# Part of the matrix loads issued from ScalarE's queue instead of SyncE's, in an 8-core heat-kernel and layernorm program

## The chip, the cores and the metric

The program runs on the 8 cores of one Trainium2 chip, each with its own 512 of 4096 rows of the result; the cores don't talk to each other. The metric is device time in microseconds of the slowest core, lower is better. All times below are microseconds (us) unless they say ns.

## The reference

`x` is 4096 x 128, `adj` 4096 x 4096 (few of its entries are not zero, but it is treated as dense), `evals` has 4096 entries, `t` one; all are f32.

```
x_spec = einsum('nk,nc->kc', adj, x)          # first product: over all rows of adj
coefs  = exp(-evals * max(t, 1e-8))[:, None]
h      = einsum('nk,kc->nc', adj, coefs * x_spec)   # second product
out    = layernorm(x + h)                     # over the 128 columns
```

Every core needs the whole first product (all of adj, 64 MiB in f32) and its own 512 rows of the second.

## The kernel before, in words

**Tiles and blocks.** adj comes to a core in 64 loads of 1 MiB (128 partitions x 2048 f32), in blocks of columns: nine blocks, 256, seven times 512, and 256 columns wide, of 4, 8, ..., 8, 4 loads. A load is split in chunks of 1024 columns: load 0 has three chunks, load n (1 to 62) the chunks 2n+1 and 2n+2, the last load four small ones; 131 in all. Each f32 value is written as a sum of two fp32r numbers, so that TensorE can multiply at its fp32r rate: ScalarE writes the high part `a_hi` (L359, a copy that rounds), VectorE the low part `a_lo` = raw - a_hi (L434). For each chunk TensorE does three products into `y_ps`: x_hi x a_hi, x_lo x a_hi (L514, L515), x_hi x a_lo (L518).

**The ring.** Loads go to `raw`, a ring of RAW = 10 places of 1 MiB. The list ARRIVALS has 67 entries in the order in which they are needed: the 64 loads, and three "turned" pieces (the core's own rows of blocks 6, 7 and 8, transposed on the host). Entry `at` goes to place `at % 10`; it may be issued when the load that had that place is used up. Four pieces of x are issued among the first loads (ahead of both halves of load 0, and of loads 2 and 3), and the places 8 and 9 hold x itself first, so those two loads wait until x is split (L305).

**Who issues.** All of ARRIVALS is issued by SyncE, in order, by one loop:

```
if gone == "turned":
    sp.wait_ge(at_lo_ready, FIRST_KT[left + 1])
else:
    sp.wait_ge(a_lo_ready, CHUNKS_THROUGH[left])
    b = block_of_load(left)
    if left == own_load(b) and b not in GIVEN:
        sp.wait_ge(turned, turned_through(FIRST_KT[b + 1] - 1))
```

The first wait (L310) is for the place of a turned piece, the second (L313) for VectorE's a_lo of the last chunk of the load that leaves, the third (L316) for TensorE's transposes out of it: each block has one "own" load with the core's own 512 rows, which TensorE transposes (L539) for the second product. As SyncE works in order, one wait holds up all later loads. ScalarE's queue carries evals and t at the start (L344, L345) and half of the output at the end.

**Order of the engines.** All engines follow one plan in chunks. ScalarE and VectorE run their loop over `c` with `h = c + 4` and split chunk h in it; TensorE multiplies chunk c. `split_high(h)` on ScalarE waits for the load and, as a_hi and a_lo are rings of SPLIT = 7 chunks, until TensorE is done with chunk h - 7. In the same loop ScalarE also evicts the transposes (L369), copies y out of PSUM (L376) and splits the scaled spectrum (L383); TensorE's second product (L556, L557, L560) and its transposes of y (L549) follow their block by a set number of chunks. In the first block TensorE also does some products that nobody reads (L571), to stay busy.

**The end.** The last load comes in four pieces of 256 KiB. After them TensorE finishes block 8, its transposes of y and the last second products; then follow the layernorm and the output.

Of the kernel before, what the change touches and what calls it, by code (L numbers as in the profile page):

```python
# [32 lines left out]
LOAD = 2048  # L33
# [5 lines left out]
LOADS = N * N // (P * LOAD)  # L39
RAW = 10  # L40
# [17 lines left out]
GIVEN = [6, 7, LAST]  # L58


ARRIVALS = []
# [22 lines left out]
CHUNKS_THROUGH = [sum(entry[0] <= load for entry in CHUNK_TABLE) for load in range(LOADS)]  # L84
# [3 lines left out]
def block_of_load(load):  # L88
    return max(b for b in range(BLOCKS) if FIRST_LOAD[b] <= load)
# [10 lines left out]
def own_load(b):  # L100
    return FIRST_LOAD[b] + OWN_AT[b]
# [21 lines left out]
def turned_through(kt):  # L123

    return sum(block_of_kt(k) not in GIVEN for k in range(kt + 1))
# [31 lines left out]
def heat_layernorm(nc, x, adj, adj_turned, evals, t, out):  # L157
    beside = plan()

    with ExitStack() as ctx:  # L160
        def sb(name, shape, dt=F32):
            return ctx.enter_context(nc.sbuf_tensor(name, shape, dt))
# [4 lines left out]
        def sem(name):  # L167
            return ctx.enter_context(nc.semaphore(name))

        raw = sb("raw", [P, RAW, LOAD])  # L170
# [50 lines left out]
        a_lo_ready = sem("a_lo_ready")  # L221
        chunk_done = sem("chunk_done")
        turned = sem("turned")
# [14 lines left out]
        rows_ready_act = sem("rows_ready_act")  # L238
        rows_ready_dve = sem("rows_ready_dve")

        def place(kind, number):
            return ARRIVALS.index((kind, number)) % RAW

# [9 lines left out]
        def x_raw(first, end):  # L253

            per = NT // X_SLOTS
            return raw[:, RAW - X_SLOTS + first // per, first % per * C:(first % per + end - first) * C]

        def x_raw_group(g):
            return x_raw(g * XT, (g + 1) * XT)
# [11 lines left out]
        def piece(flat, start, end):  # L271

            return flat[P * start:P * end].rearrange("(p c) -> p c", p=P)
# [4 lines left out]
        def loaded(load, start):  # L278

            if load == 0:  # L280
                return first_loaded[start * 2 // LOAD], 16
            if load == LOADS - 1:
                return last_loaded[start * 4 // LOAD], 16
            return whole_loaded("adj", load)

        def whole_loaded(kind, number):
            at = ARRIVALS.index((kind, number))
            return raw_loaded[at % RAW], 16 * sum(at % RAW == k % RAW for k in range(1, at + 1))
# [11 lines left out]
        @block.sync  # L300
        def _(sp):
            for at, (kind, number) in enumerate(ARRIVALS):
                if RAW - X_SLOTS <= at < RAW:

                    sp.wait_ge(x_lo_ready, (at - (RAW - X_SLOTS) + 1) * XG // X_SLOTS)  # L305
                if at >= RAW:
                    gone, left = ARRIVALS[at - RAW]
# [9 lines that stand above are left out]
                if kind == "turned":  # L317
                    width = OWN * WIDTHS[number] // P
                    sp.dma_start(raw[:, at % RAW, :width], adj_turned[GIVEN.index(number)][:, :width]).then_inc(whole_loaded(kind, number)[0], 16)
                    continue  # L320
                for load, start, size in PIECE_TABLE:
                    if load != number:
                        continue
                    if (load, start) in X_AHEAD_OF:
                        k = X_AHEAD_OF.index((load, start))
                        first, end = X_PIECES[k]
                        sp.dma_start(x_raw(first, end), piece(x, first * C, end * C)).then_inc(x_loaded[k], 16)  # L327
                    sp.dma_start(raw[:, at % RAW, start:start + size], piece(adj[load], start, start + size)  # L328
                                 ).then_inc(loaded(load, start)[0], 16)

            sp.wait_ge(rows_ready_dve, OT // 2)
            sp.dma_start(out[:, OT // 2:], out_sb[:, OT // 2:]).then_inc(out_stored, 16)
            sp.wait_ge(out_stored, 32)
# [8 lines left out]
        @block.scalar  # L342
        def _(act):
            act.dma_start(evals_sb[:], evals).then_inc(spectrum_loaded, 16)  # L344
            act.dma_start(t_sb[:], t).then_inc(spectrum_loaded, 16)  # L345
            act.wait_ge(ident_ready, 1)
            act.activation(ident_r[:], ident[:], ACT.Copy).then_inc(ident_r_ready, 1)

            def split_x_high(g):
                act.wait_ge(x_loaded[[g * XT < end for first, end in X_PIECES].index(True)], 16)  # L350
                act.activation(x_hi[:, g * XT:(g + 1) * XT].rearrange("p n c -> p (n c)"), x_raw_group(g),  # L351
                               ACT.Copy).then_inc(x_hi_ready, 1)

            def split_high(c):
                act.wait_ge(*loaded(*CHUNK_TABLE[c][:2]))
                if c >= SPLIT:

                    act.wait_ge(chunk_done, c - SPLIT + 1)
                act.activation(split_chunk(a_hi, c), raw_chunk(c), ACT.Copy).then_inc(a_hi_ready, 1)  # L359

            def evict_high(kt):
                if block_of_kt(kt) in GIVEN:
                    act.wait_ge(*whole_loaded("turned", block_of_kt(kt)))
                else:
                    act.wait_ge(turned, turned_through(kt))
                if kt >= TURNED:

                    act.wait_ge(second_done, kt - TURNED + 1)
                act.activation(at_hi[:, kt % TURNED], turned_tile(kt), ACT.Copy).then_inc(at_hi_ready, 1)  # L369

            def copy_y(b):
                act.wait_ge(chunk_done, FIRST_CHUNK[b + 1])
                if b >= 1:

                    act.wait_ge(y_transposed, b)
                act.activation(y_sb[:, :WIDTHS[b]], y_ps[:, b % 2, :WIDTHS[b]], ACT.Copy).then_inc(y_copied, 1)  # L376

            def spectrum_high(b):
                act.wait_ge(s_scaled, b + 1)
                if b >= 2:  # L380

                    act.wait_ge(second_done, FIRST_KT[b - 1])
                act.activation(s_hi[:, b % 2, :WIDTHS[b]], s_sb[:, :WIDTHS[b]], ACT.Copy).then_inc(s_hi_ready, 1)  # L383

            for c in range(-AHEAD, CHUNKS):
                h = c + AHEAD
                if h < CHUNKS:
                    for g in X_SPLIT_AT.get(h, []):
                        split_x_high(g)
                    if h == CHUNKS_THROUGH[1]:  # L390

                        act.wait_ge(t_ready, 1)
                        act.activation(coef[:], evals_sb[:], ACT.Exp, scale=neg_t[:]).then_inc(coef_ready, 1)

                        act.wait_ge(eps_ready, 1)
                        act.activation(std[:, :1], eps_sb[:], ACT.Sqrt).then_inc(root_tried, 1)
                    split_high(h)
                for kt in beside["evict"].get(c, []):
                    evict_high(kt)
                for b in beside["copy_y"].get(c, []):  # L400
                    copy_y(b)
                for b in beside["high"].get(c, []):
                    spectrum_high(b)
            copy_y(LAST)
            spectrum_high(LAST)
            act.wait_ge(second_done, KT)
            for k in range(2):
                act.activation(half(o_sb, k), half(o_ps, k), ACT.Copy).then_inc(o_copied, 1)
            act.wait_ge(root_tried, 1)
            for k in range(2):  # L410
                act.wait_ge(mean_var_ready, k + 1)
                act.activation(pair(std, k), pair(mean_var, k)[:, :, 1], ACT.Sqrt, bias=eps_sb[:]).then_inc(std_ready, 1)
            act.wait_ge(shift_ready, 1)
            for u in range(OT // 2):
                act.activation(out_sb[:, u], own_rows(u), ACT.Identity, scale=rstd[:, u:u + 1],
                               bias=shift[:, u:u + 1]).then_inc(rows_ready_act, 1)
            act.wait_ge(rows_ready_act, OT // 2)
            act.dma_start(out[:, :OT // 2], out_sb[:, :OT // 2]).then_inc(out_stored, 16)
# [215 lines left out]
```

## Time and profile before

| | |
|---|---|
| median of 2 runs (lowest to highest) | 240.69 us (239.99 to 241.38) |
| the profiled execution's own time | 240.94 us |
| its span, first to last instruction, slowest core (core 0) | 239.4 us |
| spans of all cores | 236.7 to 239.4 us |
| TensorE's mean granted clock, all cores | 0.983 to 0.996 |
| DMA | 72.35 MB, mean 302 GB/s over the span |

The profiled execution's time is 1.5 us above its span; that part lies outside the instructions. A busy share is the time in which an engine works on something; for matmuls, which are pipelined, the ends are modelled. A wait is put down to whatever came last. All rows below are of core 0.

### The profile page before, as it was taken

The numbers are of one execution on the slowest core, as the hardware profiler recorded it, in microseconds if no ns is written. First come the engines' busy times: TensorE is split into PE (matmuls) and PEld (weight loads), VectorE is DVE, ScalarE is ACT, GpSimd is POOL, SyncE is SP. The second block draws the span as 40 slices with busy tenths as digits, with TensorE's granted clock in tenths as the row PEclk, the third lists the DMA queues.
The fourth block names the chain that finished last, engine by engine and source line by source line (L and its number), as shares of the span: only waits on it lengthen the run. The fifth ranks groups of instructions, "written<-read, shape, count | busy, mean of one in ns | idle before, by whom it ended". The sixth has DMA issues, their size and how long they took to land.

```text
span 239.4 us, 3818 instructions; the slowest of 8 cores (236.7 to 239.4 us)
## 1 busy us (share of the span) xinstructions
PE 223.7 (93%) x1108; PEld 185.2 (77%) x1108; DVE 186.9 (78%) x205; ACT 161.8 (68%) x200; POOL 0.7 (0%) x6
## 2 busy tenths in 40 slices
PE   4489999999999999999999999999999999998991
PEld 3479866788788888888888888888888888888960
DVE  1367688778998898789699965996698986689814
ACT  3378668658876896688587683984477884578512
POOL 1000000000000000000000000000000000000000
PEclk9999999999999999999999999999999999999996
DMA  4999999999999999999999999999999999995001
GB/s 120 307 303 355 340 326 352 344 326 348 338 349 327 342 329 309 334 348 342 329 353 335 338 350 341 344 333 333 338 348 304 342 335 326 345 313 198 3 0 45
DMA packets 11395, 72.35 MB, mean 302 GB/s; under 512 B 1520, under 2 KB 1776, under 8 KB 3184
## 3 DMA queue, kind: packets, MB, share of 16 engines
q1 hardware_dynamic: 10944, 71.96, 89.5%
q8 instruction: 10, 0.16, 0.3%
q10 hardware_dynamic: 432, 0.15, 0.2%
q14 instruction: 9, 0.07, 0.1%
HBM read 71.84 MB, written 0.26 MB: 301 GB/s over the span
## 4 chain that ended last, share of the span: by engine, by line
PE 68%; DMA 21%; SPq 4%; ACT 2%; DVE 2%; issue 2%; DVEq 0%; ACTq 0%
DMA raw<-adj 21%; PE y_ps L518 19%; PE y_ps L514 18%; PE y_ps L515 18%; PE turn_ps L539 4%; SPq L328 3%; PE o_ps L556 3%; PE o_ps L560 3%; PE o_ps L557 3%; PE yt_ps L549 1%; DVE a_lo L434 1%; SPq L327 1%; ACT a_hi L359 1%; ACT y_sb L376 0%; DVE stats L481 0%
## 5 line engine op out<-in xcount | busy, mean ns | idle before, releaser
L434 DVE TENSOR_TENSOR a_lo<-raw,a_hi 128x1024 fp32r<-128x1024 f32 (+1 forms) x131 | 151.6, 1196 | 31.2 <-ACT a_hi L359 30.6
L359 ACT ACTIVATE a_hi<-raw 128x1024 fp32r<-128x1024 f32 (+1 forms) x131 | 129.2, 1032 | 41.0 <-DMA raw<-adj 38.4
L514 PE MATMUL y_ps<-a_hi,x_hi 128*128 128x512 f32 (+1 forms) x288 | 106.0, 375 | 6.3 <-ACT a_hi L359 6.2
L515 PE MATMUL y_ps<-a_hi,x_lo 128*128 128x512 f32 (+1 forms) x288 | 104.2, 368 | 0.0
L518 PE MATMUL y_ps<-a_lo,x_hi 128*128 128x512 f32 (+1 forms) x288 | 81.0, 370 | 0.6 <-DVE a_lo L434 0.3
L514 PEld LDWEIGHTS y_ps<-a_hi,x_hi 128*128 128x128 f32 x288 | 54.9, 191 | 16.5 <-issue 7.9
L515 PEld LDWEIGHTS y_ps<-a_hi,x_lo 128*128 128x128 f32 x288 | 54.9, 191 | 8.7
L518 PEld LDWEIGHTS y_ps<-a_lo,x_hi 128*128 128x128 f32 x288 | 50.9, 190 | 11.9 <-issue 3.3
L383 ACT ACTIVATE s_hi<-s_sb 128x512 fp32r<-128x512 f32 (+1 forms) x9 | 5.3, 585 | 18.6 <-DVE s_sb L451 18.6
L439 DVE TENSOR_TENSOR at_lo<-turn_ps,at_hi 128x512 fp32r<-128x512 f32 x22 | 15.1, 685 | 0.0
L556 PE MATMUL o_ps<-at_hi,s_hi 128*128 128x512 f32 x32 | 13.7, 429 | 0.0
L451 DVE TENSOR_TENSOR s_sb<-yt_ps,coef 128x512 f32<-128x512 f32 (+1 forms) x9 | 5.7, 629 | 9.9 <-PE yt_ps L549 9.9
L539 PE MATMUL turn_ps<-ident,raw 128*128 128x128 f32 x88 | 13.2, 272 | 0.0
L539 PEld LDWEIGHTS turn_ps<-ident,raw 128*128 128x128 f32 x88 | 10.8, 140 | 2.8
L369 ACT ACTIVATE at_hi<-turn_ps 128x512 fp32r<-128x512 f32 x22 | 12.8, 583 | 0.0
L557 PE MATMUL o_ps<-at_lo,s_hi 128*128 128x512 f32 x32 | 12.6, 392 | 0.0
L560 PE MATMUL o_ps<-at_hi,s_lo 128*128 128x512 f32 x32 | 12.2, 392 | 0.0
L376 ACT ACTIVATE y_sb<-y_ps 128x512 f32<-128x512 f32 (+1 forms) x9 | 4.9, 547 | 8.3 <-PE y_ps L518 8.3
L428 DVE TENSOR_TENSOR x_lo<-raw,x_hi 128x512 fp32r<-128x512 f32 x8 | 5.2, 688 | 3.8 <-ACT x_hi L351 3.8
L560 PEld LDWEIGHTS o_ps<-at_hi,s_lo 128*128 128x128 f32 x32 | 6.0, 188 | 1.3
L556 PEld LDWEIGHTS o_ps<-at_hi,s_hi 128*128 128x128 f32 x32 | 6.0, 189 | 1.1 <-issue 0.4
L439 DVE TENSOR_TENSOR at_lo<-raw,at_hi 128x512 fp32r<-128x512 f32 x10 | 6.8, 684 | 0.0
(38 smaller groups left out, 56.4 us busy)
## 6 DMA issues: line engine op xcount, KB each, us to landing
raw<-adj SPq DMA_DIRECT2D x62, 1024.0 KB, 22.7
raw<-adj_turned SPq DMA_DIRECT2D x2, 1024.0 KB, 24.3
raw<-adj SPq DMA_DIRECT2D x2, 512.0 KB, 8.0
raw<-x SPq DMA_DIRECT2D x2, 512.0 KB, 14.3
raw<-adj SPq DMA_DIRECT2D x4, 256.0 KB, 22.5
raw<-x SPq DMA_DIRECT2D x1, 768.0 KB, 8.3
raw<-adj_turned SPq DMA_DIRECT2D x1, 512.0 KB, 21.6
raw<-x SPq DMA_DIRECT2D x1, 256.0 KB, 2.9
```

The lines of the kernel that those rows point to most:

```text
L328: sp.dma_start(raw[:, at % RAW, start:start + size], piece(adj[load], start, start + size)).then_inc(loaded(load, start)[0], 16)
L359: act.activation(split_chunk(a_hi, c), raw_chunk(c), ACT.Copy).then_inc(a_hi_ready, 1)
L369: act.activation(at_hi[:, kt % TURNED], turned_tile(kt), ACT.Copy).then_inc(at_hi_ready, 1)
L434: dve.tensor_tensor(split_chunk(a_lo, c), raw_chunk(c), split_chunk(a_hi, c).bitcast(F32), ALU.subtract).then_inc(a_lo_ready, 1)
L439: dve.tensor_tensor(at_lo[:, kt % TURNED], turned_tile(kt), at_hi[:, kt % TURNED].bitcast(F32), ALU.subtract).then_inc(at_lo_ready, 1)
L514: pe.matmul(y, x_hi[:, n], hi[:, columns], start=c == FIRST_CHUNK[b] and i == 0, stop=False)
L515: pe.matmul(y, x_lo[:, n], hi[:, columns], start=False, stop=False)
L518: last = pe.matmul(y, x_hi[:, n], lo[:, columns], start=False, stop=c == FIRST_CHUNK[b + 1] - 1 and i == len(tiles) - 1)
L539: last = pe.transpose(turn_ps[:, kt % OT, u * P:(u + 1) * P], raw[:, place("adj", own_load(b)), start:start + P], ident[:])
L556: pe.matmul(o_ps[:], spectrum(s_hi, kt), at_hi[:, kt % TURNED], start=False, stop=False)
L557: pe.matmul(o_ps[:], spectrum(s_hi, kt), at_lo[:, kt % TURNED], start=False, stop=False)
L560: pe.matmul(o_ps[:], spectrum(s_lo, kt), at_hi[:, kt % TURNED], start=False, stop=kt == KT - 1).then_inc(second_done, 1)
```

## The change

From the eleventh entry of ARRIVALS on (`at` from 10), every odd entry is issued by ScalarE, except the turned pieces, the last load, entries whose place held a turned piece, and entries whose place held an own load that TensorE transposes. These are entries 11 to 63 without 49 and 59: 25 loads. SyncE skips them and goes on. ScalarE issues such an entry right ahead of `split_high(h)` with h = CHUNKS_THROUGH[left] + 3, where `left` is the load that had the place: that is ahead of the second chunk of load left + 2, after a wait for the a_lo of left's last chunk. For loads 11, 13, 15, 17 and 19 h is 8, 12, 16, 20 and 24. Places, semaphores and sizes stay as they are.

```
+        def by_scalar(at):
+            if at < RAW or at % 2 == 0 or ARRIVALS[at][0] == "turned" or ARRIVALS[at][1] == LOADS - 1:
+                return False
+            gone, left = ARRIVALS[at - RAW]
+            b = block_of_load(left) if gone == "adj" else left
+            return gone == "adj" and (left != own_load(b) or b in GIVEN)
...
         def _(sp):
             for at, (kind, number) in enumerate(ARRIVALS):
+                if by_scalar(at):
+                    continue
...
+            def next_load(h):
+                for at in range(RAW, len(ARRIVALS)):
+                    left = ARRIVALS[at - RAW][1]
+                    if by_scalar(at) and h == CHUNKS_THROUGH[left] + 3:
+                        act.wait_ge(a_lo_ready, CHUNKS_THROUGH[left])
+                        number = ARRIVALS[at][1]
+                        act.dma_start(raw[:, at % RAW], piece(adj[number], 0, LOAD)).then_inc(loaded(number, 0)[0], 16)
...
+                    next_load(h)
                     split_high(h)
```

## Rows read from the trace of the kernel before

**Rows 1.** The page: busy time by engine, and the DMA's slices.
```profile
PE 223.7 (93%) x1108; PEld 185.2 (77%) x1108; DVE 186.9 (78%) x205; ACT 161.8 (68%) x200; POOL 0.7 (0%) x6
...
DMA  4999999999999999999999999999999999995001
```
**Rows 2.** Windows: length, busy time and instructions by engine, PEclk, DMA share, GB/s.
```profile
13.60:38.00 24.40, 22.13 (x138) 18.15 (x137) 18.52 (x22) 17.22 (x23) 0.00 (x0) 1.00 1.00 336
38.00:220.00 182.00, 181.91 (x872) 150.85 (x873) 154.38 (x153) 131.33 (x153) 0.00 (x0) 1.00 0.99 334
220.00:234.00 14.00, 12.20 (x80) 10.24 (x79) 7.70 (x14) 5.98 (x13) 0.00 (x0) 1.00 0.01 3
234.00:240.00 6.00, 0.23 (x2) 0.04 (x1) 2.41 (x13) 1.40 (x4) 0.00 (x0) 0.62 0.14 45
```
**Rows 3.** TensorE's waits (total, times, longest): whole span; last row 38 to 220.
```profile
PE y_ps L514 <- ACT a_hi L359: 6.2, 4, 4.5
...
PE yt_ps L549 <- ACT y_sb L376: 1.1, 1, 1.1
...
PE y_ps L518 <- DVE a_lo L434: 0.2, 1, 0.2
```
**Rows 4.** The chain that ended last: start, length, what.
```profile
8.05 27.19 DMA raw<-adj
...
36.55 1.24 DVE a_lo L434
...
197.46 22.70 DMA raw<-adj
```
**Rows 5.** ScalarE's timeline, 24 to 54 us and one near the end: start, length, instruction.
```profile
24.65 2.01 ACT L359 ACTIVATE a_hi<-raw 128x1024 fp32r<-128x1024 f32 x2 [1.49 <-DMA raw<-adj]
28.19 2.01 ACT L359 ACTIVATE a_hi<-raw 128x1024 fp32r<-128x1024 f32 x2 [1.53 <-DMA raw<-adj]
...
30.64 1.06 ACT L359 ACTIVATE a_hi<-raw 128x1024 fp32r<-128x1024 f32 x1
...
35.38 2.01 ACT L359 ACTIVATE a_hi<-raw 128x1024 fp32r<-128x1024 f32 x2 [1.97 <-DMA raw<-adj]
38.01 1.06 ACT L359 ACTIVATE a_hi<-raw 128x1024 fp32r<-128x1024 f32 x1 [0.62 <-DMA raw<-adj]
...
39.66 2.94 ACT L359 ACTIVATE a_hi<-raw 128x1024 fp32r<-128x1024 f32 x3
43.66 2.01 ACT L359 ACTIVATE a_hi<-raw 128x1024 fp32r<-128x1024 f32 x2 [1.07 <-DMA raw<-adj]
46.92 2.01 ACT L359 ACTIVATE a_hi<-raw 128x1024 fp32r<-128x1024 f32 x2 [1.25 <-DMA raw<-adj]
50.78 2.01 ACT L359 ACTIVATE a_hi<-raw 128x1024 fp32r<-128x1024 f32 x2 [1.85 <-DMA raw<-adj]
53.64 2.01 ACT L359 ACTIVATE a_hi<-raw 128x1024 fp32r<-128x1024 f32 x2 [0.85 <-DMA raw<-adj]
...
205.15 1.06 ACT L359 ACTIVATE a_hi<-raw 128x1024 fp32r<-128x1024 f32 x1 [1.96 <-DMA raw<-adj]
```
**Rows 6.** TensorE's timeline: first product of chunk 19 and of chunk 21.
```profile
46.79 0.39 PE L514 MATMUL y_ps<-a_hi,x_hi 128*128 128x512 f32 x1
...
50.33 0.48 PE L514 MATMUL y_ps<-a_hi,x_hi 128*128 128x512 f32 x1
```
**Rows 7.** ScalarE's timeline: its queue's first issue.
```profile
1.07 0.42 ACTq L344 DMA_DIRECT2D evals_sb<-evals  x1
```
**Rows 8.** SyncE's timeline: two bursts of issues.
```profile
6.04 3.38 SPq L328 DMA_DIRECT2D raw<-adj  x5
...
24.91 2.39 SPq L328 DMA_DIRECT2D raw<-adj  x4
```
**Rows 9.** The page, DMA issues: count, size, median us from issue to landing.
```profile
raw<-adj SPq DMA_DIRECT2D x62, 1024.0 KB, 22.7
```
**Rows 10.** SyncE's waits: total, times, longest.
```profile
SPq L316 <- PE turn_ps L539: 55.8, 5, 12.0
```

## The prediction

> **What bounds the kernel now.** I read the page first: TensorE is busy 93% of the span, and the DMA engines are at nine tenths or more in every slice from the second to the thirty-fifth [rows 1]. Two candidates, so I cut the span into stages. From 38 to 220 us TensorE is busy 181.9 of 182.0 us, and the DMA engines are full as well (334 GB/s) [rows 2]. Which of the two leads is told by TensorE's waits: in that stretch it waits 0.2 us in all [rows 3]. So after 38 us every microsecond that TensorE is kept waiting is lost for good; the DMA only keeps pace. Before 38 us it is the other way round: the chain of waits begins with one long DMA piece that ends at 35.24 us (load 6 landing) [rows 4], and ScalarE's splits start when a load arrives, with 0.6 to 2 us of idle time ahead of them [rows 5]. TensorE's 6.2 us of waiting for a_hi lie here. So the time is: arrival of the first seven or eight loads, then 182 us of TensorE without a gap, then the tail. The waits longest on the list, ScalarE for DMA and SyncE for a free place, cost nothing themselves.
>
> How much slack is there just after 38 us? Load n (n from 1 on) has chunks 2n+1 and 2n+2. Load 9 arrives at 43.66, its first split ends 1.0 later, and TensorE starts chunk 19 at 46.79: 2.1 us spare. Load 10: 46.92, chunk 21 at 50.33: 2.4 spare [rows 5, 6]. At load 6 nothing is spare: the chain itself goes through it.
>
> **What the change moves.** 25 of the 57 loads behind the tenth place go from SyncE's queue to ScalarE's: of the 28 odd places from 11 to 65, all but 49 (a turned load), 59 (its place was a turned load's) and 65 (the last load). SyncE's part of an issue only moves. ScalarE gains 25 issues at 0.42 us, the time of the evals issue on its queue [rows 7]: 10.5 us on an engine that is busy 161.8 of 239.4 us [rows 1]. Four of them fall before 60 us; each stands in front of a split that is not the first of its load, while the next thing ScalarE waits for is a DMA anyway. I put them at nothing; without that cover they are 4 x 0.42 = 1.7 us. The added semaphore wait asks for the a_lo of the chunk four back. VectorE's a_lo of chunk 13 starts 0.1 us behind its a_hi (36.55) and takes 1.24 us [rows 4], so VectorE is about one chunk behind and I put this at nothing too; if it were not met, every split behind it on ScalarE, and TensorE behind those, would stand until VectorE is there, one a_lo (1.24 us) per issue.
>
> **What is new is a second queue beside a deep one.** At 9.4 us SyncE has already issued loads 3 to 7, and loads 9 to 12 follow in one burst from 24.91 [rows 8]. A load of before lands a median 22.7 us after its issue [rows 9], about seven loads' worth of queue. In the new kernel load 11 is issued by ScalarE when it comes to chunk 8, about 25.7 us (load 3's chunks start at 24.65, 1.0 each) [rows 5], onto a queue that is empty. If the DMA engines serve the two queues in turn, load 11 does not wait behind loads 5 to 10; it takes half the DMA rate at once, and everything in SyncE's queue gets the other half. TensorE takes the loads strictly in order, so load 11 early is worth nothing and loads 5 to 10 late cost. The Trainium skill, "DMA: Bandwidth & Descriptors", section "Queues, rings and completion order", says just this: each DMA engine goes round robin over the queues that have work, packet by packet. No row of this trace separates it from service in order of issue.
>
> Worked load by load. An arrival is the start of the load's first split; the DMA work of a load is the distance between arrivals in before [rows 5] (load 5: 2.45, load 6: 4.74, load 7: 2.63, load 8 about 2.6 as its first chunk is second in the run at 39.66, load 9: 3.0, load 10: 3.3, load 12: 2.9), and 3.2 for an odd load out of its turn (the mean of nine from 24.65 to 53.64).
> - 25.7: load 4 has 2.5 left and shares with 11: arrives 30.7. 11 has 0.7 left, done at 32.1; 5 then has 1.75 left: 33.85 (30.64 before, +3.2).
> - ScalarE comes to chunk 12 one split later, 34.85, and issues 13. Load 6 has 3.74 left: 13 is done at 41.25, 6 at 41.8 (+6.4). Load 7: 44.4.
> - Chunk 16 at 45.4 issues 15. Load 8 has 1.6 left, shared: 48.6 (+8). 15 has 1.6 left, so load 9 arrives at 53.2 (+9.5).
> - Chunk 20 at 54.2 issues 17. Load 10 has 2.3 left, shared: 58.8 (+11.9).
> - Load 11 is there already, and 19 is issued by 61.8, so load 12 arrives at about 63.4 (+9.8).
> TensorE: load 9 gives 9.5 - 2.1 = 7.4 us of stall and load 10 gives 11.9 - 2.4 = 9.5. Load 12 is late by 9.8, and with a spare time like that of 9 and 10 it asks for less than load 10. The largest decides: **9.5 us**, all of it by 60 us. Later loads are late in the DMA's order by three or so odd loads at most, about 9 to 10 us, no more than TensorE is late by then, so they add nothing.
>
> What comes back: at 220 us TensorE waits 1.1 us for the copy of y_sb [rows 3]; that copy stands in ScalarE's order behind splits of the last loads. With TensorE 9.5 us late and the DMA's last byte not, that wait goes. What could come late next is the end: the last pieces are issued at 197.46 and take 22.7 us [rows 4], and one load before them leaves little room (a split at 205.15 that had waited 1.96 for its DMA) [rows 5]. With TensorE 9.5 us later this has that much more room. Net +8.4 us: the span goes from 239.4 to 247.8, the profiled execution from 240.94 to 249.3. That execution is 0.25 above the median of the runs, so I say **249.0 us**.
>
> Bounds of the unknown terms: sharing between nothing (order of issue, 0 us) and 9.5; issues 0 to +1.7, the wait for a_lo 0 to +5 (four times 1.24); the wait at 220 us -1.1 or 0. TensorE's clock: it is granted full speed from 38 to 220 us, and a mean of 0.62 from 234 to 240, where TensorE has done 0.23 us of work [rows 2], so it falls towards 1.2 GHz after the engine stops. The new gaps of some us ahead of loads 6 to 10 could bring that on. About 110 chunks take 182 us, 1.65 each; three of them at half speed behind load 10 cost 5 us. I take nothing, because those ahead of load 10 are hidden by the wait for it, and keep +5 for the top.
>
> **Rivals.**
> 1. Only the first jump counts, because ScalarE's own arrivals, now late, put off the next issues until queues are level: loads 5 to 10 are late by one load, 3.2 us, with no slack at load 6. 3.2 - 1.1 = +2.1: 242.8. For it: each further issue hangs on an arrival. Against: each still meets four or five loads in SyncE's queue.
> 2. The DMA serves in order of issue, or both queues are one: 0 to +1.3 us for three uncovered issues; I take 0.4, 241.3. The Trainium skill, same page, section "Issuing engines are not separate DMA queues", has it that several issuers only save issue time; by that rule alone nothing changes here.
> 3. The other side: faster. SyncE stands 55.8 us, five times, before a place that TensorE must still transpose [rows 10], and every load behind it stands too; ScalarE can pass it, and the early loads could come faster with two queues. Worth: all that TensorE waits for the DMA outside the first load, 6.2 - 4.5 = 1.7, plus 1.1 at 220 us: 2.8 us, 238.1. It decides only if the DMA then moves more in 13.6 to 38 us than 336 GB/s; 1% is 0.24 us. Against: its engines were full already [rows 2].
> 4. The jumps as forecast, and the clock falls in the gaps: 254 to 256.
>
> **Numbers.** Forecast 0.62 (its own range 246 to 253), rival 1 0.12, rival 2 0.10, rival 3 0.08, rival 4 0.08. The measurement tells about 2% from no change: 235.9 and 245.5 are the borders. Slower: forecast without 0.02 of it, and rival 4: 0.68, and 0.02 of rival 1. Same: 0.10 of rival 1, rival 2, 0.02 of the forecast, half of rival 3: 0.26. Faster: the other half of rival 3, 0.04, for the case that TensorE's own work before 38 us moves up with the loads and the gain is twice as large. The range from 241.5 to 254.5 leaves out rival 3, half of rival 2 and half of rival 4, 0.17 together, and 0.03 of the forecast.
>
> **What would show it.** Right: TensorE's wait for a_hi before 62 us grows from 6.2 to about 15 us and it has no gap from then to the end; splits of load 6 start near 42 us, of load 10 near 59, those of load 11 right behind; issues by ScalarE land within 6 to 7 us at first, those of SyncE later than 25. The DMA stays full, and its last load lands near 221 us with TensorE's tail longer. Wrong: odd and even loads land in the order of their places; or TensorE's wait stays near 6 us; or a granted clock under 1 between 20 and 70 us (rival 4).

## The result, and the profile after

The changed kernel takes 249.24 us (median of 11 runs, 248.92 to 250.27), the kernel before it on the same chip 241.65 (10 runs, 239.99 to 242.88). The ratio is 1.0323, with a 95% interval of 1.0295 to 1.0352: slower. The profiled execution took 249.69 us with a span of 248.1 (core 6), against 240.94 and 239.4 before: +8.7 in the span. Chips differ: on two of those used below the kernel before itself took 245.8 and 245.4 us, so times are compared only with runs on the same chip. No profile of the kernel before was taken on other chips. In one run below (tiny) the cores of one die ran longer than those of the other in two of four executions, so its ratio is of the other two and its rows are of a core of the other die.

Lines of the changed kernel: a_hi is L369, ScalarE's new issue L378, a_lo L454, the products L534, L535 and L538.

The page, against [rows 1]: busy time, granted clock (tenths) and DMA (tenths) by slice, the two queues (packets, MB, share of 16 engines), and the loads (count, size, median us from issue to landing):

```profile
PE 229.0 (92%) x1108; PEld 186.6 (75%) x1108; DVE 186.0 (75%) x205; ACT 160.4 (65%) x200; POOL 0.7 (0%) x6
...
PEclk9979999799999999999999999999999999999997
DMA  6999999999999999999999999999999949990001
...
q1 hardware_dynamic: 7344, 45.75, 55.9%
q10 hardware_dynamic: 4032, 26.36, 31.9%
...
raw<-adj SPq DMA_DIRECT2D x37, 1024.0 KB, 19.9
raw<-adj ACTq DMA_DIRECT2D x25, 1024.0 KB, 11.9
```

The 25 loads did go to a second queue, q10, and land 11.9 us after their issue, where SyncE's take 19.9. The DMA is as full as before. So nothing was saved or lost in bytes; what changed is their order. Windows of the kernel after, and below them the kernel before in stretches that [rows 2] has together (length, busy time and instructions of TensorE, its weight loads, VectorE, ScalarE and GpSimd, granted clock, DMA share, GB/s):

```profile
13.60:38.00 24.40, 22.07 (x132) 18.60 (x132) 17.90 (x20) 16.84 (x24) 0.00 (x0) 0.93 1.00 331
38.00:62.00 24.00, 19.69 (x83) 14.84 (x83) 14.23 (x14) 11.74 (x13) 0.00 (x0) 0.93 0.99 336
62.00:120.00 58.00, 57.35 (x267) 45.32 (x265) 51.82 (x53) 44.27 (x53) 0.00 (x0) 1.00 1.00 336
120.00:180.00 60.00, 60.00 (x286) 49.64 (x285) 48.54 (x49) 42.04 (x50) 0.00 (x0) 1.00 1.00 334
```
```profile
38.00:62.00 24.00, 24.00 (x113) 19.67 (x114) 20.03 (x21) 17.76 (x22) 0.00 (x0) 1.00 1.00 340
62.00:120.00 58.00, 57.91 (x276) 47.49 (x276) 50.81 (x51) 42.88 (x49) 0.00 (x0) 1.00 1.00 335
120.00:180.00 60.00, 60.00 (x285) 49.69 (x284) 50.37 (x51) 42.20 (x50) 0.00 (x0) 1.00 1.00 341
```

Read the instruction counts, not the busy time: TensorE is behind by 6 matmuls at 38 us (132 against 138 in the first window), does 30 fewer from 38 to 62 and 9 fewer from 62 to 120; from 120 to 180 it keeps pace. 45 matmuls at 181.91/872 = 0.21 us [rows 2] are roughly 9.4 us. So the loss lies between 13 and 120 us, most of it before 62, while the DMA moves 331 to 336 GB/s.

The granted clock of 0.93 in the first two windows is a mean of full speed and of two short stretches at half of it (1.2 GHz), which narrower windows of the kernel after show:

```profile
13.60:24.90 11.30, 10.68 (x70) 9.91 (x71) 9.57 (x12) 9.07 (x15) 0.00 (x0) 0.85 1.00 322
46.40:50.00 3.60, 3.60 (x9) 2.82 (x10) 3.18 (x4) 2.01 (x2) 0.00 (x0) 0.53 0.97 348
```

The first of them lies ahead of ScalarE's first issue (24.97, below), so it is not of the change.

How the loads arrive shows on ScalarE's timeline, against [rows 5] (start, length, instruction, and in brackets the idle time before it and what ended it):

```profile
24.97 0.35 ACTq L378 DMA_DIRECT2D raw<-adj  x1
...
28.03 2.01 ACT L369 ACTIVATE a_hi<-raw 128x1024 fp32r<-128x1024 f32 x2 [1.13 <-DMA raw<-adj]
...
37.49 2.01 ACT L369 ACTIVATE a_hi<-raw 128x1024 fp32r<-128x1024 f32 x2 [1.97 <-DMA raw<-adj]
43.82 1.06 ACT L369 ACTIVATE a_hi<-raw 128x1024 fp32r<-128x1024 f32 x1 [4.32 <-DMA raw<-adj]
...
51.24 1.06 ACT L369 ACTIVATE a_hi<-raw 128x1024 fp32r<-128x1024 f32 x1 [2.29 <-DMA raw<-adj]
...
56.72 1.06 ACT L369 ACTIVATE a_hi<-raw 128x1024 fp32r<-128x1024 f32 x1 [3.47 <-DMA raw<-adj]
...
57.69 2.94 ACT L369 ACTIVATE a_hi<-raw 128x1024 fp32r<-128x1024 f32 x3
63.38 1.06 ACT L369 ACTIVATE a_hi<-raw 128x1024 fp32r<-128x1024 f32 x1 [2.75 <-DMA raw<-adj]
...
70.13 1.06 ACT L369 ACTIVATE a_hi<-raw 128x1024 fp32r<-128x1024 f32 x1 [1.40 <-DMA raw<-adj]
```

These are the issue of load 11, then the first splits of loads 4, 6, 7, 9 and 10, the run with load 10's second chunk and both of load 11's, and loads 12 and 14. ScalarE waits for the DMA ahead of each of 6, 7, 9, 10, 12 and 14, and not at all for load 11: it has been lying there. Load 10 starts at 56.72 against 46.92 before.

That the two queues share is seen in the DMA queues by window (24.9 to 28.8 us, 28.8 to 29.4, 28 to 31 and 31 to 34; packets, MB, share of 16 engines):

```profile
q1 hardware_dynamic: 178, 1.33, 99.6%
...
q10 hardware_dynamic: 12, 0.10, 48.1%
...
q1 hardware_dynamic: 86, 0.61, 59.9%
q10 hardware_dynamic: 50, 0.41, 38.7%
...
q10 hardware_dynamic: 62, 0.51, 51.4%
q1 hardware_dynamic: 62, 0.48, 47.6%
```

Load 11 is issued at 24.97, but until 28.8 all packets of loads are still SyncE's: the first of load 11 comes 3.9 us after its issue. From 28 to 31 its queue moves 0.41 MB, then from 31 to 34 0.51 beside 0.48: half and half, although seven or eight loads stand in SyncE's queue and load 11, from 32.91 on with load 13, in the other. The Trainium skill, "DMA: Bandwidth & Descriptors", section "Queues, rings and completion order", says that each DMA engine goes round robin between the queues that have work; the 62 packets of either queue agree.

TensorE's timeline gives the lag chunk by chunk. In the kernel after, the first product of chunk 15 (load 7), the one that follows chunk 16, and the first of chunks 21 and 37:

```profile
45.02 0.47 PE L534 MATMUL y_ps<-a_hi,x_hi 128*128 128x512 f32 x1 [2.92 <-ACT a_hi L369]
...
49.77 0.46 PE L576 MATMUL o_ps<-at_hi,s_hi 128*128 128x512 f32 x1
...
57.93 0.47 PE L534 MATMUL y_ps<-a_hi,x_hi 128*128 128x512 f32 x1 [0.19 <-ACT a_hi L369]
...
85.69 0.40 PE L534 MATMUL y_ps<-a_hi,x_hi 128*128 128x512 f32 x1
```

Chunk 21 stood at 50.33 [rows 6], so it is 7.6 us late; chunk 37 stood at 75.64 before (the row below, of the kernel before), so it is 10.0 late, and every chunk from there to the last block is 10.0 to 10.2 late.

```profile
75.64 0.40 PE L514 MATMUL y_ps<-a_hi,x_hi 128*128 128x512 f32 x1
```

The chain of waits of after (start, length, what) names the load that set the last part of it: load 14, issued by SyncE at 31.63 and landed 38.4 us later, where the median before was 22.7 [rows 9].

```profile
31.63 38.37 DMA raw<-adj
```

TensorE's waits (total, times, longest), against [rows 3]:

```profile
PE y_ps L534 <- ACT a_hi L369: 10.1, 6, 3.3
...
PE y_ps L538 <- DVE a_lo L454: 1.0, 6, 0.2
```

The wait for a_hi grew from 6.2 only to 10.1, less than the loss. From 30 to 60 us TensorE waits 5.2 us for a_hi and 0.7 for a_lo, where it waited 0.3 for either before; and behind the wait of 2.92 us the chunks 15 and 16 run at the lower clock and take 4.75 us (45.02 to 49.77) for 2.88 before (39.83 to 42.71). These are 7.2 of the 7.6 us. The clock adds nothing to the loss in the end: at chunk 21 TensorE stands again, for load 10 (its split starts at 56.72 and takes 1.06, the product starts at 57.93), and without the slower chunks it would have stood there the longer. The wait of 1.1 us for y_sb near 220 us is gone from the list.

### The profile page after: what moved, and what is told of

The parts are those of the page before. It is cut to its first block, busy times and chain, and to the rows that moved or that the text cites. A ratio compares the mean times of both kernels' runs of the same rounds, so it can differ in the third digit from the quotient of the medians.

```text
span 248.1 us, 3818 instructions; the slowest of 8 cores (245.3 to 248.1 us)
## 1 busy us (share of the span) xinstructions
PE 229.0 (92%) x1108; PEld 186.6 (75%) x1108; DVE 186.0 (75%) x205; ACT 160.4 (65%) x200; POOL 0.7 (0%) x6
## 4 chain that ended last, share of the span: by engine, by line
PE 68%; DMA 24%; DVE 3%; SPq 2%; ACT 1%; issue 1%; DVEq 0%; ACTq 0%
DMA raw<-adj 24%; PE y_ps L538 18%; PE y_ps L534 18%; PE y_ps L535 18%; PE o_ps L576 3%; PE turn_ps L559 3%; PE o_ps L580 3%; PE o_ps L577 3%; DVE a_lo L454 2%; PE yt_ps L569 1%; SPq L338 1%; SPq L337 1%; ACT a_hi L369 1%; DVE stats L501 0%; DVE at_lo L459 0%
## 5 line engine op out<-in xcount | busy, mean ns | idle before, releaser
L454 DVE TENSOR_TENSOR a_lo<-raw,a_hi 128x1024 fp32r<-128x1024 f32 (+1 forms) x131 | 150.7, 1196 | 34.0 <-ACT a_hi L369 33.4
L369 ACT ACTIVATE a_hi<-raw 128x1024 fp32r<-128x1024 f32 (+1 forms) x131 | 127.8, 1030 | 38.1 <-DMA raw<-adj 32.0
L534 PE MATMUL y_ps<-a_hi,x_hi 128*128 128x512 f32 (+1 forms) x288 | 107.5, 379 | 10.2 <-ACT a_hi L369 10.1
L535 PE MATMUL y_ps<-a_hi,x_lo 128*128 128x512 f32 (+1 forms) x288 | 105.4, 372 | 0.0
L538 PE MATMUL y_ps<-a_lo,x_hi 128*128 128x512 f32 (+1 forms) x288 | 82.7, 377 | 1.4 <-DVE a_lo L454 1.0
L534 PEld LDWEIGHTS y_ps<-a_hi,x_hi 128*128 128x128 f32 x288 | 55.6, 193 | 22.4 <-issue 13.8
L538 PEld LDWEIGHTS y_ps<-a_lo,x_hi 128*128 128x128 f32 x288 | 51.3, 193 | 14.7 <-issue 6.3
L535 PEld LDWEIGHTS y_ps<-a_hi,x_lo 128*128 128x128 f32 x288 | 55.8, 194 | 8.5
L388 ACT ACTIVATE at_hi<-turn_ps 128x512 fp32r<-128x512 f32 x22 | 12.8, 583 | 0.0
## 6 DMA issues: line engine op xcount, KB each, us to landing
raw<-adj SPq DMA_DIRECT2D x37, 1024.0 KB, 19.9
raw<-adj ACTq DMA_DIRECT2D x25, 1024.0 KB, 11.9
```

Of the source, the lines that this page charges most:

```text
L454: dve.tensor_tensor(split_chunk(a_lo, c), raw_chunk(c), split_chunk(a_hi, c).bitcast(F32), ALU.subtract).then_inc(a_lo_ready, 1)
L534: pe.matmul(y, x_hi[:, n], hi[:, columns], start=c == FIRST_CHUNK[b] and i == 0, stop=False)
L535: pe.matmul(y, x_lo[:, n], hi[:, columns], start=False, stop=False)
L538: last = pe.matmul(y, x_hi[:, n], lo[:, columns], start=False, stop=c == FIRST_CHUNK[b + 1] - 1 and i == len(tiles) - 1)
```

## The experiments

Three theories stood. **A**: ScalarE's queue is empty when it issues, SyncE's is deep, and they share half and half; so odd loads pass the loads that TensorE needs first. **B**: the odd loads are issued too late, as ScalarE comes to them only between its splits. **C**: the issues and waits on ScalarE, or two busy queues as such, cost the time.

For all runs the lag of TensorE behind the kernel before is worked out in one way: the start of a chunk's first product on the profiled core, less that of before (on the chip of the first profile). "All" is after's 25 loads. The lags of runs on other chips hold the difference of the chips too, and the cores of one run start a chunk up to 2.6 us apart (before, chunk 100: 178.8 to 181.4 us), so a microsecond between two rows says little.

```
first product of chunk      13     21     37    100    130
before (us)               36.6   50.3   75.6  180.1  227.7
after          all        +2.1   +7.6  +10.0  +10.2   +8.9
again          all        +3.2   +8.4  +10.5  +10.5   +9.3
early          11-19      +3.7   +8.8  +10.6  +10.6   +9.3
early2         11-19      +2.2   +7.3   +8.7   +8.8   +7.6
one            11         +2.7   +3.7   +3.3   +3.4   +2.2
late           35 on      +0.6   +0.5   +3.0  +10.7   +9.5
lag9           all        +0.1   +5.3   +6.5   +6.7   +6.6
in_order       23         +0.5   +3.3   +5.3   +6.0   +6.2
in_turn        23         -0.5   -0.4   +2.0   +8.5   +7.2
balanced       30         +5.0   +4.6   +4.2   +4.3   +5.2
sp_late        none       +0.5   +0.1   +0.8   +0.8   +2.9
issue_only     none       -1.3   -1.2   -1.4   -1.4   +0.2
```

The first four ran on one chip (kernel before: 245.84 us, 19 runs).

**sp_late**: SyncE issues everything in order again, but no earlier than ScalarE would.

```
-                    continue
+                    sp.wait_ge(a_hi_ready, CHUNKS_THROUGH[ARRIVALS[at - RAW][1]] + 2)
...
-                    next_load(h)
```

> Nothing on ScalarE's queue: SyncE issues all loads in their order again, but holds the same 25 odd loads back until ScalarE has come to the chunk at which it issues them in the changed kernel. Theory A (a shallow second queue lets odd loads pass the deep one): one queue, no passing, so the time of before, 240 to 242.5 us, with TensorE's wait for a_hi near 6 us. Theory B (the odd loads come late because they are issued three chunks late): most of the loss is back, 246 to 250 us.

246.10 us, ratio 1.0019 (0.9967 to 1.0071). The times expected were for the chip of the first profile; by the ratio and the lag (0.8 us at chunk 100) it is A's outcome. The odd loads are issued no earlier than at the change's places (load 13 at 31.07 and load 15 at 37.62, 28.25 and 35.25 in before), and nothing is lost: B falls.

**lag9**: the same 25 issues by ScalarE, six chunks later.

```
-                    if by_scalar(at) and h == CHUNKS_THROUGH[left] + 3:
+                    if by_scalar(at) and h == CHUNKS_THROUGH[left] + 9:
```

> The changed kernel with ScalarE's issues put off by six more chunks (nine behind the load that left instead of three), nothing else. Theory A: load 11 is then issued at about 37 us and, with the 11.7 us that such a load took, lands near 49, about when its turn comes, so it passes at most one load: loads 5 and 6 are on time, the rest late by at most 3 us, time 240 to 244 us. Theory B: issuing later can only make it worse, 252 us or more. Theory C (the 25 issues themselves cost ScalarE or the DMA time): no change against the changed kernel, 248 to 250 us.

247.62 us, ratio 1.0077 (1.0035 to 1.0118). Later issue is better (6.7 us of lag, on a chip where five loads at the change's distance gave 10.6), against B; the same number of issues costs less, against C. A is right in sign, but not in the size that it hoped for: 6.7 us of lag remain. The trace says why. Load 11 is issued at 35.30 and load 13 at 42.74, and load 10 arrives only at 54.40:

```profile
35.30 0.33 ACTq L378 DMA_DIRECT2D raw<-adj  x1
...
42.74 0.33 ACTq L378 DMA_DIRECT2D raw<-adj  x1
...
54.40 1.06 ACT L369 ACTIVATE a_hi<-raw 128x1024 fp32r<-128x1024 f32 x1 [4.31 <-DMA raw<-adj]
```

Load 11 landed at 47.1 and load 13 at 54.45, beside load 10 at 54.26: two odd loads still took DMA time ahead of it. In the change it is three: loads 11, 13 and 15 landed at 36.6, 44.8 and 55.3, load 10 at 56.6.

**early, early2**: ScalarE issues only entries 11 to 19; SyncE all others. The same kernel on two chips.

```
-            if at < RAW or at % 2 == 0 or ...
+            if at < RAW or at > 19 or at % 2 == 0 or ...
```

> Only the first five of the 25 loads (places 11 to 19) go by ScalarE, SyncE issues the rest. Theory A: all jumps ahead of TensorE's first full stretch are there, so nearly the whole loss is: load 10 lands near 56.5 us as in the changed kernel, stall 7.6 to 9 us less 1.1 at the end, 246.5 to 249.5 us. Theory C: a fifth of the loss, 242 to 243.5 us.

> Places 11 to 19 alone by ScalarE, as in the run early, on this chip: there the kernel before itself took 245.8 us, which hides a loss at the start behind a later end of the loads. Theory A: 1.025 to 1.033. Theory C: a fifth of 1.032, 1.006.

250.65 us and 1.0161 (1.0096 to 1.0226) on the first chip; 248.79 us and 1.0353 (1.0311 to 1.0394) on a chip where the kernel before took 240.74. The expected times of early were for the chip of the first profile; early2, expected as a ratio, lies just above A's 1.025 to 1.033 and far above C's 1.006. In lag the two are nearer to each other than in the ratio (10.6 us at chunk 100 on the first chip, 8.8 on the second), so most of the difference in the ratio is the kernel before, slower on the first. Five loads of 25 carry most of the loss, 8.8 us of lag or more where all have 10.2. The window from 38 to 62 us of early2 is after's again, with 84 matmuls for 83:

```profile
38.00:62.00 24.00, 19.72 (x84) 15.15 (x85) 14.53 (x14) 11.82 (x13) 0.00 (x0) 0.93 0.99 338
```

**late**: ScalarE issues only from entry 35 on (13 loads, not 14 as counted below).

```
-            if at < RAW or at % 2 == 0 or ...
+            if at < 35 or at % 2 == 0 or ...
```

> Only places 35 and later: 14 of the 25 loads go by ScalarE. Theory A: TensorE starts as before, and at 125 to 200 us it has 4 to 8 us of spare time behind a landing, so odd loads ahead of their turn cost nothing there; near 203 us the spare is 1 to 2 us and loads 57 to 60 can be late by one or two loads (3 to 6 us): 240 to 245 us, the stall near 205 us and none before 120. Theory C: 14 of 25 of the loss, 245 to 246 us, with no such place.

250.09 us, ratio 1.0138 (1.0072 to 1.0204). The size is near what both expected, the place is a miss for A: the stall was looked for near 205 us and is not there. TensorE is 3.0 us late at chunk 55, 5.6 at chunk 65 and 10.7 from chunk 75 (140.5 us in before) on. Its two windows:

```profile
62.00:120.00 58.00, 57.38 (x267) 45.61 (x266) 48.28 (x49) 40.93 (x49) 0.00 (x0) 1.00 1.00 329
120.00:180.00 60.00, 55.55 (x252) 43.91 (x251) 47.35 (x48) 40.45 (x49) 0.00 (x0) 0.97 1.00 335
```

34 matmuls are missing from 120 to 180 us (252 for 286 in after). ScalarE issued load 37 at 112.85 and had it at 125.0, while load 33, issued by SyncE at 94.87, landed at 132.6. In both places tried, the loss comes where ScalarE begins, and once. The spare time that A counted on did not cover load 33, 13.4 us later than in before (119.1). The 2.5 us between chunks 21 and 37 lie ahead of ScalarE's first issue (104.3) and are not the change's.

The next four ran on a chip with the kernel before at 241.53 us (13 runs).

**again**: the changed kernel once more.

> The changed kernel once more, on the chip of the next three and beside the same runs of the kernel before, as the chips differ. All theories: 1.03 of the kernel before (1.025 to 1.035).

249.78 us, ratio 1.0321 (1.0265 to 1.0377), the same as the first time.

**one**: ScalarE issues entry 11 alone.

```
-            if at < RAW or at % 2 == 0 or ...
+            if at != RAW + 1 or at % 2 == 0 or ...
```

> Only load 11 goes by ScalarE. Theory A: it passes loads 6 to 10, these land about 3 us late, load 11 is in at about 37 us; TensorE loses 1 to 3 us ahead of 45 us and gets the 1.1 us at the end back: ratio 1.00 to 1.01. Theory C: 1/25 of the loss, no change that can be measured, and no new wait of TensorE ahead of 45 us.

243.24 us, ratio 1.0063 (1.0029 to 1.0098). This is one jump by itself: load 6 arrives at 38.09, 2.7 us later than before, and TensorE is 2.7 us late at chunk 13 and 3.7 at chunk 21; the wait for y_sb then gives 1.2 back at the end. Loads 6 to 10, all passed by load 11, are split 2.7 to 3.6 us later than before, about the length of one load (3.2); load 12, which follows load 11 in either kernel, lands at 52.7 for 53.5. The run of six splits below is loads 10, 11 and 12.

```profile
38.09 2.00 ACT L369 ACTIVATE a_hi<-raw 128x1024 fp32r<-128x1024 f32 x2 [3.15 <-DMA raw<-adj]
...
50.01 5.81 ACT L369 ACTIVATE a_hi<-raw 128x1024 fp32r<-128x1024 f32 x6 [0.73 <-DMA raw<-adj]
```
```profile
38.00:62.00 24.00, 22.71 (x101) 18.69 (x102) 20.94 (x21) 20.07 (x24) 0.00 (x0) 0.93 1.00 341
39.30:42.80 3.50, 3.50 (x9) 2.74 (x10) 3.31 (x4) 2.61 (x4) 0.00 (x0) 0.51 1.00 339
```

In the window the granted clock is 0.93 on average, as it is 0.51 from 39.3 to 42.8, behind the gap ahead of load 6. There TensorE is busy all the time and does 9 matmuls in 3.5 us, where the rest of the window has 0.2 us for each. So the extra 1.0 us between the chunks 13 and 21 is the clock's.

**balanced**: ScalarE also issues odd loads 1 to 7, 9, and two of the four pieces of x, so that both queues start together.

```
+            for k, number in ((1, 1), (3, 3), (None, 5), (None, 7)):
...
+                act.dma_start(raw[:, number], piece(adj[number], 0, LOAD)).then_inc(loaded(number, 0)[0], 16)
```

> The same 25 loads by ScalarE and also loads 1, 3, 5, 7 and 9 and two of the four pieces of x, issued at the start so that both queues carry about the same bytes ahead of any load. Theory A (it is not the second queue but its being empty beside a deep one): neighbours land within about one load of each other, loads 5 to 10 late by at most 3 us, ratio 1.00 to 1.015 though ScalarE issues 30 loads instead of 25. Theory C (each issue of ScalarE, or two queues at all, costs): 1.03 or more.

246.95 us, ratio 1.0204 (1.0145 to 1.0263): a miss. The queues were not level. With the two pieces of x, ScalarE's queue had more to carry, load 3 landed at 30.2, behind load 4 at 26.7, and TensorE waited for a piece of x:

```profile
PE y_ps L544 <- DVE x_lo L458: 5.0, 1, 5.0
```

So it lost 5.5 us before chunk 9. But from there to chunk 100 it lost nothing more, with 30 loads on ScalarE's queue. That speaks for A, as no queue starts empty beside a deep one, but less than it seems: ScalarE's loads 11 to 19 land 3.9 to 4.5 us later than in before, which a TensorE that is 5 us late already does not feel. A load as late as load 10 in the change (9.8 us) would still have shown.

**tiny**: SyncE issues everything; ScalarE issues, in the same 25 places and behind the same waits, a load of t into an unused tile, 128 packets of 4 bytes.

```
-                        act.dma_start(raw[:, at % RAW], ...)
+                        act.dma_start(spare[:, at:at + 1], t).then_inc(spare_loaded, 16)
```

> SyncE issues every load as before; ScalarE issues 25 transfers of 512 bytes (t, to a spare tile) at the 25 places instead, so its issues and its wait for a_lo are there and no load passes another. Theory A: no change, ratio 0.995 to 1.005. Theory C: most of the loss, 1.02 to 1.03.

250.86 and 247.43 us, ratio 1.0299 (1.0182 to 1.0416); 252.03 is the median of all four. A miss, and no answer. Core 0, from 38 to 220 us:

```profile
38.00:220.00 182.00, 179.09 (x836) 145.52 (x835) 149.39 (x148) 127.33 (x147) 0.00 (x0) 1.00 0.96 325
```

The DMA share falls to 0.96 and the rate to 325 GB/s, against 0.99 and 334 [rows 2], and SyncE's loads take 25.4 us on this core for 22.7 [rows 9]. So the 3200 small packets come with a slower DMA; how they do it is not shown. The run does not separate the cost of issuing.

**issue_only**: tiny, with 25 transfers of a single packet of 32 bytes. It and the next ran on the chip of early2 (240.74 us, 13 runs).

```
-                        act.dma_start(raw[:, at % RAW], ...)
+                        act.dma_start(spare[:1, at], evals[:1, :8]).then_inc(spare_loaded, 16)
```

> SyncE issues every load as before; ScalarE issues 25 transfers of 32 bytes in one packet each (a piece of evals, to a spare row), with its wait for a_lo, at the 25 places. This has the issues without the 128 packets of 4 bytes that each transfer of the run before last had. Theory A: ratio 0.997 to 1.004 and the DMA full, so that what the 128-packet transfers cost was their packets. Theory C: 1.02 to 1.03.

241.94 us, ratio 1.0045 (1.0012 to 1.0079), and a window that is before's:

```profile
38.00:220.00 182.00, 181.60 (x869) 149.76 (x867) 153.59 (x151) 130.71 (x152) 0.00 (x0) 1.00 0.99 333
```

25 issues and their waits for a_lo cost 0.3 to 1.9 us together, so the part of C that is about ScalarE falls as the cause of 8 us. The other part, two busy queues, is not tested by packets this small; in the change the DMA kept its share of 0.99 to 1.00, and the next run has both queues busy. The Trainium skill, "DMA: Bandwidth & Descriptors", section "Issuing engines are not separate DMA queues", has it that several issuers only save issue time. Of the DMA's rate that is true here (a share of 0.99 to 1.00 in the windows after the change as before it), of the time it is not: 1.0323, as the order of service changed.

**in_turn**: entries 11 to 19 ten chunks later than in the change, the others four, the last two of the 25 back to SyncE.

```
+                    if by_scalar(at) and h == CHUNKS_THROUGH[left] + (13 if at < 20 else 7):
```

> ScalarE issues 23 loads, but each so that it lands about in its turn: places 11 to 19 thirteen chunks behind the load that left (instead of three), places 21 to 57 seven chunks; 61 and 63 go back to SyncE. Theory A (only passing costs): load 11 is issued near 41 us and lands near 52, load 13 near 59, each beside its neighbours; TensorE loses at most 2 us ahead of 62 us and nothing later: ratio 0.995 to 1.01. Theory C (ScalarE's issues or two queues as such cost): 23 of 25 of the loss, 1.025 or more.

247.95 us, ratio 1.0309 (1.0276 to 1.0341): a miss for A, as the time alone lies where C had it; the trace tells them apart. Through the first loads it went as A says: loads 11 and 12 landed at 51.4 and 52.5, loads 13 and 14 at 59.1 and 59.2, and TensorE is not late up to chunk 25 (-0.4), with both queues busy. So C's second part falls as well. But where the distance steps from 13 to 7, load 21 is issued ahead of load 19, and ScalarE has to wait for load 19:

```profile
71.41 3.89 ACT L369 ACTIVATE a_hi<-raw 128x1024 fp32r<-128x1024 f32 x4
85.75 1.06 ACT L369 ACTIVATE a_hi<-raw 128x1024 fp32r<-128x1024 f32 x1 [10.45 <-DMA raw<-adj]
```

Load 19, behind load 21 on one queue, landed at 85.6, load 21 at 78.5. TensorE goes from 2.0 us late at chunk 37 to 8.4 at chunk 45. A single load issued out of turn, by the edit's own fault, cost 6.3 us.

**in_order**: the same with the distance falling by steps that keep the order. Another chip, the kernel before at 245.38 us (15 runs).

```
+                    if by_scalar(at) and h == CHUNKS_THROUGH[left] + (12 if at < 20 else max(7, 31 - at)):
```

> The run in_turn with its order mended: there load 21 was issued ahead of load 19, as seven chunks for 21 come before thirteen for 19. Now twelve chunks for places 11 to 19, falling by two per place to seven from 25 on, so ScalarE's loads keep their order; 23 loads by ScalarE, 61 and 63 by SyncE. Theory A: TensorE's stall at 82 to 90 us (5 to 6 us, 1.2 ahead of it) is gone and no other comes: ratio 0.995 to 1.008. Theory C: unchanged, 1.025 or more.

247.55 us, ratio 1.0084 (1.0052 to 1.0117), just above what A expected, on a chip where, as with early, a slower kernel before may hide a part. The stall of in_turn is gone. 3.3 us of lag at chunk 21 remain (5.3 at chunk 37), as load 11 (51.0) still lands ahead of load 10 (52.3), and load 12 behind them at 59.3. No version with two queues beat the kernel before.

## Why the prediction came out as it did

The forecast was 249.0 us by load jumping; 249.24 was measured, and rivals 1 to 3 fell. A is what is left of the theories, by sp_late, lag9, early2, one, issue_only and the first loads of in_turn together. But one step of the sum failed, and a second one that hung on it made up for that: that the end came within 0.3 us of the forecast is in part luck.

The step that failed: "it takes half the DMA rate **at once**". The half was right, the moment was not. Load 11 is issued at 24.97, 0.7 us earlier than forecast, but its first packet comes at 28.8, 3.9 us after the issue; it lands at 36.63, not 32.1. Load 4, forecast late by 2.5, was not touched (28.03 for 28.19).

```
lateness (us) of load     4     6     7     9    10    12
forecast               +2.5  +6.4  +6.4  +9.5 +11.9  +9.8
measured               -0.2  +2.1  +5.8  +7.6  +9.8  +9.7
```

By 62 us TensorE had therefore lost 7.6 us (chunk 21), not 9.5. What hung on this was "so they add nothing", of the later loads. The even loads 12 to 18 are 9.7 to 10.5 us late, about as forecast; but as TensorE was only 7.6 late by then, they took the rest: +2.4 by chunk 37. The end is 10.0 where 9.5 was forecast.

The rest, by the steps:
- *Issues at nothing.* Right within issue_only's 0.3 to 1.9 us, which also holds the added wait for a_lo. An issue took 0.33 to 0.35 us, not 0.42.
- *Minus 1.1 us at the end.* Right: the lag falls from 10.2 at chunk 100 to 8.9 at chunk 130, and the wait for y_sb is gone.
- *The clock.* The granted clock did fall, to 0.53 from 46.4 to 50 us, so the sign that the prediction gave for rival 4, "a granted clock under 1 between 20 and 70 us", was met. Its price (+5) was not paid: the fall cost 1.9 us in chunks 15 and 16, which the wait for load 10 covered, as the reason for taking nothing had it. Behind load 10 the clock did not fall.
- *What would show it.* Load 6 near 42 came at 37.5, load 10 near 59 at 56.7. TensorE's wait "about 15" was 10.1. ScalarE's first loads took 11.4 to 11.9 us, not 6 to 7: the delay of 3.9 us is most of that. SyncE's loads 9 to 14 took 26.1 to 38.4 us, over 25 as said; the median of all, 19.9, is lower, as its queue has 25 loads less.
- *Rival 1* (one jump only, +2.1) is the run one: that kernel has +2.3 in its span, 1.0 of it the clock's. The change has three jumps before load 10.
- *Rival 2* fell by the shared windows, *rival 3* as the DMA moved 331 GB/s from 13.6 to 38 us, not more than 336.

Open: why the first packets of an empty queue come 3.9 us late (that work already handed to the DMA engines goes first is only argued); where the kernel before spends 5 us more on two of the chips.

## What to carry to other kernels

A stream that is used in order belongs on one queue, or on two that are equally deep at every moment: the DMA engines share by queue, not by age, so a load on an empty queue passes everything that waits in the deep one, at the cost of about its own length of DMA time (2.7 to 3.6 us in the run one) to each load that it passes. In these runs the price is paid where two-queue issue begins (entry 11 or 35) and where one load is issued out of turn, and hardly grows with the number of loads (five cost 8.8 us of lag, all 25 10.2). When the consumer has no gaps left, look at the order of arrival, load by load, before looking at the rate.

## What the runs showed that was not expected

- A 1 MiB load on the short queue beside a full one took 11.9 us at the median (shortest 6.6); the first 3.9 us of load 11's went by before a packet of it was served. In issue_only, where one packet of 32 bytes is all that the second queue holds, it came 3.5 to 5.1 us after its issue, 25 times; the evals load of before, issued at 1.07 us with the DMA engines idle, had its first packet by 3.0.
- 25 transfers of 128 packets of 4 bytes, 12.8 KB in all, came with a DMA rate of 325 GB/s over 182 us, for 334 in before, and with 3% of the time (two executions, 1.8 to 4.2%); 25 of a single packet came with 0.45%.
- A single wait of TensorE came with a stretch at half the clock: 2.9 us ahead of chunk 15 in the change (0.53 from 46.4 to 50 us), 1.9 us ahead of chunk 13 in one (0.51 from 39.3 to 42.8). The other digit of 7 in the page's row stands at 12.4 to 18.6 us, ahead of the change's first issue.
